# Gated cross-attention with a feed-forward layer: row maxima are turned whole, split on VectorE and placed by two transfers, and the first transfers are reordered

### What is the reference?

```python
# x (8, 256, 512), ctx_512 (8, 256, 128), all float32
x = x + jnp.tanh(g_xattn[0]) * attention(layernorm(x), ctx_512, ctx_512)  # 32 query heads, 8 key/value heads, depth 16
x = x + jnp.tanh(g_ffn[0]) * ffn(layernorm(x), ...)
# attention: scores = q k^T / 4, softmax over the 256 keys, weights v
# ffn: out = (silu(x gate_w^T * gate_s) * (x up_w^T * up_s)) down_w^T * down_s   (512 -> 1408 -> 512)
```

### What does the change do?

`split_maxima` on GpSimd is gone. The turn takes `negmax` itself, unsplit, once its maxima are done. VectorE then makes the high row from the turned bank, and the low row as the turned bank less the high row, also for the first two units; the rows lie side by side on 16 partitions, and two transfers place them. In the prologue the transfer of the first maxima goes ahead of the high part of unit 3's queries and of the loads of the next keys and x, the maxima of unit 1 go ahead of x and of unit 4's queries, three small loads of scales go to a later step, the first turn is made one score group earlier, and the statistics of batch 2 move from the end of step 0 to the start of step 1.

```diff
@@ buffers
-        m_parts = [sb(att, f"m_parts{h}", [P, 2, UH * ST], F32R) for h in range(2)]
-        m_rows = [sb(att, f"m_rows{h}", [2 * UH * ST, P]) for h in range(2)]
+        m_rows = [sb(att, f"m_rows{h}", [UH * ST, 2, P], F32R) for h in range(2)]
@@ SyncE
             def place_maxima(u):
                 sp.wait_ge(m_copied, u + 1)
-                sp.dma_start(q_st[u % QSLOTS][HIROW:LOROW + 1, :, :].bitcast(F32), m_rows[u % 2][:, :]).then_inc(m_in[u % 2], 16)
+                for part in range(2):
+                    sp.dma_start(q_st[u % QSLOTS][HIROW + part:HIROW + part + 1, :, :].bitcast(F32),
+                                 m_rows[u % 2][:, part, :].bitcast(F32)).then_inc(m_in[u % 2], 16)
...
-            for k in range(UNITS):
+            for k in range(UNITS - 1):
                 pass_first_high(k)
             load_v(0)
+            place_maxima(0)
+            pass_first_high(UNITS - 1)
             sp.wait_ge(keys_done, 2)
             load_k(1)
-            load_x(2)
-            place_maxima(0)
-            sp.dma_start(gs_col[:, :], gate_s).then_inc(scales_in, 16)
...
             def step(b, k, first, last):
...
+                if u == 0:
+                    place_maxima(1)
+                    load_x(2)
                 if u + 4 < ALL:
                     pass_q(u + 4)
-                if turned_early(u) < ALL:
-                    place_maxima(turned_early(u))
+                if 0 < u < ALL - 1:
+                    place_maxima(u + 1)
...
+                if b == 1 and k == 1:
+                    load_scales()
@@ GpSimd
-            def split_maxima(u):
-                pool.wait_ge(max_done, PAIRS * (u + 1))
-                if u >= 2:
-                    pool.wait_ge(m_turned, u - 1)
-                waited(pool, pool_passed)
-                pool.tensor_scalar(m_parts[u % 2][:, 0, :], negmax[u % 2][:, :], 1.0, 0.0, ALU.mult, ALU.add).then_inc(m_hi_done, 1)
-                pool.wait_ge(m_hi_done, u + 1)
-                pool.tensor_tensor(m_parts[u % 2][:, 1, :], negmax[u % 2][:, :], m_parts[u % 2][:, 0, :].bitcast(F32),
-                                   ALU.subtract).then_inc(m_lo_done, 1)
@@ VectorE
-            def copy_maxima(u):
+            def maxima_rows(u):
                 dve.wait_ge(m_turned, u + 1)
-                dve.wait_ge(m_in[u % 2], 16 * (u // 2))
-                dve.tensor_copy(m_rows[u % 2][:, :], tr_ps[0:2 * UH * ST, 0:P]).then_inc(m_copied, 1)
+                if u >= 2:
+                    dve.wait_ge(m_in[u % 2], 32 * (u // 2))
+                turned_maxima = tr_ps[0:UH * ST, 0:P]
+                dve.tensor_copy(m_rows[u % 2][:, 0, :], turned_maxima).then_inc(m_hi_done, 1)
+                dve.wait_ge(m_hi_done, u + 1)
+                dve.tensor_tensor(m_rows[u % 2][:, 1, :], turned_maxima, m_rows[u % 2][:, 0, :].bitcast(F32),
+                                  ALU.subtract).then_inc(m_copied, 1)
...
             for u in range(HEAD):
                 for t in range(PAIRS):
                     maxima(u, t)
+                if u == 0:
+                    maxima_rows(0)
...
             def step(b, k, first, last):
...
-                if started and turned_early(u) < ALL:
-                    copy_maxima(turned_early(u))
+                if u == 1:
+                    for t in range(ST):
+                        batch_moments(2, t, t == 0)
+                if started and u + 1 < ALL:
+                    maxima_rows(u + 1)
                 for v, t in scored[0:2]:
                     maxima(v, t)
+                if not started:
+                    maxima_rows(1)
...
-                if first and k == 0:
-                    for t in range(ST):
-                        batch_moments(2, t, t == 0)
@@ ScalarE
-            for k in range(1, UNITS):
+            for k in range(1, UNITS - 1):
                 pass_first_low(k)
             act.wait_ge(gates_in, 32)
             act.activation(tgates[:, :], gates[:, :], ACT.Tanh).then_inc(tanh_done, 1)
-            copy_maxima(0)
+            act.wait_ge(m_copied, 1)
+            pass_first_low(UNITS - 1)
             copy_queries(1, 0)
...
-                if not started:
-                    copy_maxima(turned_early(u))
@@ TensorE
             def turn_maxima(u):
-                pe.wait_ge(m_lo_done, u + 1)
-                pe.transpose(tr_ps[0:2 * UH * ST, 0:P], m_parts[u % 2][:, :, :].rearrange("p a n -> p (a n)").bitcast(F32),
-                             ident[:, :]).then_inc(m_turned, 1)
+                pe.wait_ge(max_done, PAIRS * (u + 1))
+                pe.transpose(tr_ps[0:UH * ST, 0:P], negmax[u % 2][:, :], ident[:, :]).then_inc(m_turned, 1)
...
                 if j == 0:
-                    pe.wait_ge(m_in[u % 2], 16 * (u // 2 + 1))
+                    pe.wait_ge(m_in[u % 2], 32 * (u // 2 + 1))
...
             for t in range(PAIRS):
                 scores(1, t)
-                if t == 1:
+                if t == 0:
                     pe.wait_ge(qt_lo_done, 1)
                     turn_maxima(0)
```

More of the change, by code:

```diff
@@ L108, in scored_in @@
     return [divmod(n, PAIRS) for n in range(first, min(first + PAIRS, PAIRS * UNITS * B))]
-def turned_early(u):
-    return u + 1
 def x_loaded(b):
@@ L237, in build @@
         m_hi_done = sem("m_hi_done")
-        m_lo_done = sem("m_lo_done")
         m_turned = sem("m_turned")
@@ L378, in _, with load_scales @@
             sp.dma_start(gates[:, 1:2], g_ffn.partition_broadcast(P)).then_inc(gates_in, 16)
-            for k in range(UNITS):
+            for k in range(UNITS - 1):
                 pass_first_high(k)
             load_v(0)
+            place_maxima(0)
+            pass_first_high(UNITS - 1)
             sp.wait_ge(keys_done, 2)
             load_k(1)
-            load_x(2)
-            place_maxima(0)
-            sp.dma_start(gs_col[:, :], gate_s).then_inc(scales_in, 16)
-            sp.dma_start(us_col[:, :], up_s).then_inc(scales_in, 16)
-            sp.dma_start(down_row[:, :], down_s.partition_broadcast(P)).then_inc(scales_in, 16)
+            def load_scales():
+                sp.dma_start(gs_col[:, :], gate_s).then_inc(scales_in, 16)
+                sp.dma_start(us_col[:, :], up_s).then_inc(scales_in, 16)
+                sp.dma_start(down_row[:, :], down_s.partition_broadcast(P)).then_inc(scales_in, 16)
             def step(b, k, first, last):
@@ L584, in _ @@
             norm_batch(1, True)
-            split_maxima(0)
             pool.wait_ge(tanh_done, 1)
@@ L593, in step @@
                 norming = not last and b is not NORMS
-                if turned_early(u) < ALL:
-                    split_maxima(turned_early(u))
                 if k == 0 and not last:
@@ L693, in maxima @@
                 if t == 0 and u >= 2:
-                    dve.wait_ge(m_lo_done, u - 1)
+                    dve.wait_ge(m_turned, u - 1)
                 dve.tensor_reduce(negmax[u % 2][:, 4 * t:4 * t + 4], s_ps[t % 2][:, :, :], AX.X, ALU.max,
@@ L884, in copy_queries @@
                 act.activation(qt[:, :, :], tr_ps[:, :].rearrange("p (j s) -> p j s", j=2), ACT.Copy).then_inc(qt_copied, 1)
-            def copy_maxima(u):
-                act.wait_ge(m_turned, u + 1)
-                act.activation(m_rows[u % 2][:, :], tr_ps[0:2 * UH * ST, 0:P], ACT.Copy).then_inc(m_copied, 1)
             def exponents(u, j, reused):
@@ L1136, in step @@
                 scored = scored_in(u)
-                early = turned_early(u)
+                early = u + 1
                 before = (b, k - 1) if k else (b - 1, UNITS - 1)
```

### What does the profiler show before the change?

One profiled execution on the slowest core, in us unless ns is written; L12 is line 12 of the kernel. 1 busy time (PEld: TensorE's weight loads), 2 busy tenths in 40 slices (PEclk: granted clock), 3 DMA queues, 4 the chain that ended last, 5 costly groups with the idle time before them and its releaser, 6 DMA issues.

```text
span 526.3 us, 7958 instructions
## 1 busy us (share of the span) xinstructions
PE 494.8 (94%) x2711; PEld 363.5 (69%) x2711; DVE 297.7 (57%) x452; ACT 254.7 (48%) x453; POOL 246.6 (47%) x309
## 2 busy tenths in 40 slices
PE   4799999999999999999699999999999999999994
PEld 3775656665656666556368888888888888888883
DVE  6737879888888877789623333425244333432224
ACT  1046778888888878787632223222232222232221
POOL 6746476766675866344123143432525225341222
PEclk9959999999999999999999999999999999999998
DMA  6946877878897857771105000140001500012002
GB/s 170 215 102 170 239 200 220 245 209 223 249 242 199 213 157 202 199 215 44 42 0 201 1 1 0 61 179 0 0 0 60 179 0 0 14 66 80 1 0 82
DMA packets 39154, 61.58 MB, mean 117 GB/s; under 512 B 4609, under 2 KB 24145, under 8 KB 38609
## 3 DMA queue, kind: packets, MB, share of 16 engines
q1 hardware_dynamic: 37696, 59.31, 39.8%
q10 hardware_dynamic: 1424, 1.84, 1.7%
HBM read 35.40 MB, written 17.04 MB: 100 GB/s over the span
## 4 chain that ended last, share of the span: by engine, by line
PE 49%; DVE 2%; issue 0%; DVEq 0%; ACT 0%
PE gu_ps L1242 31%; PE acc_ps L1253 15%; PE gu_ps L1092 1%; DVE low_table L718 1%; PE o_ps L1075 1%; DVE y_sb L827 0%; PE t_ps L1061 0%; PE tr_ps L1083 0%; DVE y_sb L831 0%; DVE attn L708 0%; DVE hid L820 0%; DVE silu L815 0%; DVEq L126 0%; ACT probs L896 0%; DVE rden L703 0%
## 5 line engine op out<-in xcount | busy, mean ns | idle before, releaser
L896 ACT ACTIVATE probs<-t_ps 128x512 f32<-128x512 f32 x256 | 148.0, 597 | 37.8 <-PE t_ps L1061 23.5
L695 DVE TENSOR_REDUCE negmax<-s_ps 128x4 f32<-128x1024 f32 x128 | 150.6, 1217 | 23.7 <-PE s_ps L1043 23.5
L1242 PE MATMUL gu_ps<-xt_hi,w_sb 128*128 128x512 f32 x352 | 139.1, 395 | 0.4 <-DVE hid L820 0.4
L1242 PE MATMUL gu_ps<-xt_lo,w_sb 128*128 128x512 f32 x352 | 139.0, 395 | 0.0
L636 POOL TENSOR_TENSOR hid_lo<-hid,hid_hi 128x512 fp32r<-128x512 f32 x44 | 57.0, 1295 | 144.4 <-ACT hid_hi L995 144.4
L1061 PE MATMUL t_ps<-q_st,keys 67*128 67x512 f32 x256 | 111.8, 452 | 5.0 <-DMA q_st<-m_rows 3.3
L815 DVE SCALAR_TENSOR_TENSOR silu<-th,gu_ps 128x512 f32<-128x512 f32 x44 | 30.3, 688 | 136.8 <-ACT th L987 136.8
L1043 PE MATMUL s_ps<-keys,q_st 65*128 65x256 f32 x512 | 84.6, 288 | 1.3 <-DMA q_st<-qt_parts 1.3
L1043 PEld LDWEIGHTS s_ps<-keys,q_st 65*128 65x128 f32 x512 | 80.2, 194 | 6.7 <-issue 1.7
L987 ACT ACTIVATE th<-gu_ps,half_gs 128x512 f32<-128x512 f32 x44 | 30.3, 689 | 108.5 <-PE gu_ps L1242 108.5
L1242 PEld LDWEIGHTS gu_ps<-xt_hi,w_sb 128*128 128x128 f32 x352 | 66.1, 188 | 17.3 <-issue 0.8
(11 more groups left out here) (77 smaller groups left out, 441.4 us busy)
## 6 DMA issues: line engine op xcount, KB each, us to landing
q_st<-qt_parts SPq DMA_DIRECT2D x120, 128.0 KB, 3.9
w_scratch<-weights SPq DMA_DIRECT2D x16, 528.0 KB, 4.6
w_sb<-w_scratch SPq DMA_DIRECT2D x16, 528.0 KB, 4.9
x_scratch<-x_ring SPq DMA_DIRECT2D x8, 512.0 KB, 3.7
c_res<-x_scratch SPq DMA_DIRECT2D x4, 1024.0 KB, 5.3
out<-y_sb SPq DMA_DIRECT2D x16, 256.0 KB, 2.0
x_ring<-x SPq DMA_DIRECT2D x7, 512.0 KB, 5.8
k_raw<-ctx_t SPq DMA_DIRECT2D x28, 128.0 KB, 2.9
```

Of the source, the lines that this page charges most:

```text
L695: dve.tensor_reduce(negmax[u % 2][:, 4 * t:4 * t + 4], s_ps[t % 2][:, :, :], AX.X, ALU.max, negate=True).then_inc(max_done, 1)
L896: act.activation(probs[n % PSLOTS][:, :], t_ps[j % 2][:, :], ACT.Exp, scale=RSCALE).then_inc(exp_done, 1)
L1242: mm = pe.matmul(gu_ps[slot][:, half, :], as_kind(w[:, k, i * P:(i + 1) * P]), as_kind(part[:, k, :]), start=(k == 0 and part is xt_hi), s ...
```

### How long did it take before?

| | before |
|---|---|
| median of the timed runs | 529.32 us |
| the profiled execution's own time | 528.13 us |
| its span in the profile | 526.3 us |
| busy: TensorE matmul / VectorE / ScalarE / GpSimd | 94% / 57% / 48% / 47% |
| 0 to 17 us: TensorE busy, granted clock, DMA share | 8.49 us, 1.00, 0.75 |
| 17 to 38 us | 17.66 us, 0.75, 0.73 |
| 38 to 100 us | 60.17 us, 0.97, 0.79 |
| 100 to 200 us | 96.62 us, 1.00, 0.79 |
| 100 to 200 us: VectorE / ScalarE / GpSimd busy | 82.25 / 83.30 / 66.58 us |
| 250 to 526 us: TensorE busy, granted clock, DMA share | 264.03 us, 0.99, 0.13 |

### What did the forecast say?

The prediction took TensorE's order to set the pace in the attention stage, with waits for GpSimd's split. It summed 4.3 + 1 + 2.5 = 7.8 us won, so 521.5 us, range 517.0 to 526.0, with 0.86 for faster.

### What happened to the run time?

The kernel now needs 4.1% more time.

The kernel after the change takes 549.22 us (median of 4 runs, 546.41 to 551.33), the kernel before 529.29 us: a ratio of 1.0406, 95% interval 1.0367 to 1.0445. It is about 20 us slower. The profiled execution took 546.41 us, its span is 544.6 us.

A forecast was written before the change was run, and what follows sets the result against it.

The forecast's parts named there:

- a unit ahead of its use: Placing the maxima rows: the second transfer lands later, but a unit before it is needed; no cost counted.
- the 0.27 us that was forecast for a waiting unit: Attention stage: TensorE's gain per unit waiting for GpSimd's split, about 0.27 of 0.36 us; 16 times, 4.3 us.
- a possible gain in the prologue: After the prologue: a shorter idle may keep TensorE's granted clock up in the next stretch; nothing counted.
- Removing the wait for GpSimd's split: Attention stage: the turn starts once VectorE's maxima are there; of 17 waits, 7.7 us, it wins 4.3 + 1 us.
- The 1 us counted as won of the one wait of 1.9 us: Attention stage, TensorE's longest wait for GpSimd's split: 1 us of its 1.9 us is won.
- No cost on VectorE: VectorE's 0.28 us copy becomes two operations, 0.7 us; fits its idle time, barely in layer-norm statistics units; no cost.
- VectorE on the path: VectorE's added 0.4 us per unit sets the pace in all 32 units: 13 us lost, about 534 us; slower overall 0.08.
- The prologue: First maxima's transfer goes ahead of keys and x; TensorE's 3.34 us wait until 27.58 ends near 25: 2.5 us won.

### Why was the prediction wrong?

I forecast 521.5 us and the kernel took 549.2 us. The main cause is the shape of the two transfers that place the maxima rows. Put alone into the otherwise unchanged kernel before, two transfers of one row each took it from 527.9 to 547.4 us; with a single transfer in their place, of the two rows and a row of zeros, the kernel after took 530.5 us.

The step that failed was the sentence that the second transfer lands later, "but a unit ahead of its use". I had never taken the landing time from the trace, nor the slack. The old transfer landed 2.34 us after its issue (median of units 1 to 31). In one unit it was issued at 107.43 us for a product at 111.35 us, with 1.6 us to spare. Over units 1 to 31 the median to spare was 1.2 us, and in two units it was 0.04 us: the transfer was already at the edge there. The new ones are issued 0.32 us later after the turn, the later one lands 3.85 us after the first issue (median), and TensorE wants them sooner. The slack was gone, and TensorE waited 15.9 us in all for this transfer, where it had waited 3.3 us once.

Why they land late: the old transfer, two rows as its outer count, left 3 completion marks and passed a transfer issued before it in 9 of 31 units. Each one-row transfer leaves 16 marks, and in 31 units none passed one of the 128 to 528 KB transfers ahead. In 20 of these units a transfer issued earlier was still under way 1.2 us after the maxima's issue; in 14 of the 20 the maxima landed 0.3 to 0.4 us after the last such transfer. In the other six they landed 0.7 to 2.4 us after it, and what they waited for there is not shown. The Trainium skill, page "DMA: Bandwidth & Descriptors", section "Why a DMA increments its semaphore by 16 and not by 1", says that a transfer uses as many DMA engines as the largest number up to 16 that divides its slowest dimension that isn't 1, on both sides. It says as well that only these engines each post a completion and that the issuer writes the rest of the 16 at once. The marks agree: 1 and 2 for the old transfer, 16 for a one-row transfer, 1 and 3 for one of three rows. That the number of transfers is the smaller part is shown by splitting the old one into halves that keep two rows each: 531.0 us against 527.9.

What was in flight is not one fixed thing: with the maxima issued ahead of the queries the kernel took 550.4 us; transfers of the weights, x, the keys or the scales then stood in front in 21 of 31 units.

The larger part of the loss came by way of the clock. Of the 18.3 us by which the profiled span grew, 12.6 us are busy time of TensorE on as many instructions as before (507.4 us against 494.8). The kernel after had a mean granted clock of 0.963 over 544.6 us, before 0.983 over 526.3 us: 20 us against 9 us of full clock not granted, worked out as one less the share, times the span. After the 3.45 us wait that ended at 86.25 us, the clock was 0.70 from 88 to 94 us. A stretch at 1.2 GHz began during six of the eight longest waits for the transfer or right behind them, and with the two one-row transfers put alone into the kernel before, the mean clock fell in the same way, from 0.983 to 0.957. That the waits bring the clock down is read from this order in time; no run set them apart. The figures for the 29 steps from unit 2's turn to the last add up, by an estimate, to nearly the 20.4 us lost there: 15.3 us of waits and 12.0 us of clock, less 7.8 us for 29 steps shorter by the 0.27 us that was forecast for a waiting unit. The prediction had no term for a lower clock: it named the clock only as a possible gain in the prologue, and counted nothing.

The other steps, one by one. Removing the wait for GpSimd's split: right, 7.7 us fell to 0.3 us, and most steps without another wait last 6.8 to 7.0 us instead of 7.20, near the 0.27 us forecast; it was spent on waiting for the transfer. The 1 us counted as won of the one wait of 1.9 us, at the last unit: wrong, TensorE there waited 3.5 us for VectorE's rows, which stood behind VectorE's four reductions of weights (4.7 us in a row), where it had waited 1.9 us for the split and then 1.1 us for VectorE's copy; the clock stood at 1.2 GHz from 268.9 to 279.1 us, in the kernel before at 2.4 GHz there. No cost on VectorE: it holds for its busy time, but its second operation delays the issue by 0.32 us; VectorE on the path, the strongest way to end slower that I named, was not the cause, as the transfers alone show. The prologue: right in direction and too small. The first product came 3.1 us earlier, where 2.5 us had been forecast; the clock then stayed at 1.00 from 17 to 38 us (0.75 before), and at the turn of unit 2 the kernel after was 7.5 us ahead. Put alone into the kernel before, the new order gained 4.9 us (523.1 us).

Left open: how the 7.4 us between the new order alone (523.1 us) and VectorE's rows with one transfer of three rows (530.5 us) split between the bigger transfer and VectorE's later issue. The kernel before with the new order and three rows took 528.1 us, but its interval of 0.8% covers much of the gap. In the traces 6.9 us of it is busy time of TensorE (499.6 us against 492.7), at a mean granted clock of 0.977 against 0.990.

### What carries over to other kernels?

Before a small transfer between two engines is reshaped, read its time from issue to landing and the moment its reader wants it; the difference is the whole budget. Read it for every unit: here it was 1.6 us in the unit looked at, 1.2 us at the median and 0.04 us at the least. Look at the outer count of a small transfer: with 16 it landed here behind every large transfer issued before it, with two it at times passed one. And when a step gets shorter, everything that was "a unit ahead" comes closer by as much.

### What did the runs show of the hardware?

- One 16 KB transfer of two rows landed at a median of 2.34 us; two 8 KB transfers of one row landed at a median of 2.46 us in the 11 units where nothing issued earlier was still under way 1.2 us after their issue, and of 4.08 us in the other 20.
- In the kernel before, 0.6 us more of landing time (two half transfers) cost 0.7%, and 1.4 us more (two one-row transfers) cost 3.1%: the loss grew faster than the delay.
- With a wait of 1.66 us that ended at 41.72 us, the granted clock was 0.54 over the stretch from 40 to 46 us; in the kernel before, the granted clock was 1.00 from 100 to 200 us. Waits of 0.89 and 1.00 us, ended at 103.52 and 133.85 us, had no such stretch, and waits of 0.83 to 1.06 us that ended at 193.82, 224.13 and 247.31 us had one.
